# A two-stage kernel of one core: finish, norms, copies, key parts and masks at other steps, and the expert weights loaded behind the second stack

**Profile.** The page is one execution under the profiler, slowest core; times in us unless marked ns, Lnnn a source line. Parts: engine busy times, 40 slices in busy tenths (PEclk is TensorE's granted clock), DMA queues, the critical chain, the costliest instruction groups (busy, mean ns, idle before and its releaser), DMA issues.

```text
span 854.8 us, 16377 instructions
## 1 busy us (share of the span) xinstructions
PE 732.8 (86%) x5585; PEld 371.1 (43%) x5610; DVE 566.5 (66%) x1388; ACT 461.5 (54%) x935; POOL 489.8 (57%) x717
## 2 busy tenths in 40 slices
PE   3688889898989998878778899999998989899975
PEld 1224344444444444334333255555645555455421
DVE  4435646545555545447976688979888898688664
ACT  1456566566666666551033465556465565455682
POOL 4544537465656565764744655758567584355452
PEclk9789999999999999989657699999999999799975
DMA  2996657564756666622913232342433314312051
GB/s 80 125 140 77 81 69 74 90 79 81 89 78 78 81 80 82 84 44 69 194 33 48 92 49 100 112 130 80 115 125 95 124 72 118 128 69 97 35 148 49
DMA packets 73490, 76.83 MB, mean 90 GB/s; under 512 B 10473, under 2 KB 66146, under 8 KB 73408
## 3 DMA queue, kind: packets, MB, share of 16 engines
q1 hardware_dynamic: 68896, 70.75, 43.4%
q0 software_dynamic: 3552, 4.24, 1.9%
q10 hardware_dynamic: 960, 0.79, 0.8%
HBM read 13.37 MB, written 6.92 MB: 24 GB/s over the span
## 4 chain that ended last, share of the span: by engine, by line
PE 33%; POOL 14%; SPq 10%; issue 9%; DVE 8%; ACT 5%; DMA 3%; POOLq 0%; DVEq 0%; ACTq 0%
PE ring_mr_pv L1086 6%; SPq L735 6%; PE av_er L843 4%; POOL squares_experts L1910 3%; DVE ffn_stack L1706 3%; PE av_er L1067 3%; PE ring_mr_pv L1045 3%; PE misc L1135 3%; PE misc L1127 3%; SPq L637 2%; POOL q_stack_probs L2061 2%; ACT q_stack_probs L1313 2%; POOL parts_rows L1899 2%; PE ring_mr_pv L827 2%; PE misc L888 1%
## 5 line engine op out<-in xcount | busy, mean ns | idle before, releaser
L1184 ACT ACTIVATE squares_experts<-ring_mr_pv 128x512 f32<-128x512 f32 x320 | 182.2, 605 | 131.5 <-PE ring_mr_pv L827 128.7
L1313 ACT ACTIVATE q_stack_probs<-av_er 128x512 f32<-128x512 f32 x320 | 174.0, 596 | 140.6 <-PE av_er L1067 140.2
L1706 DVE TENSOR_REDUCE ffn_stack<-ring_mr_pv 128x1 f32<-128x512 f32 (+3 forms) x352 | 205.9, 632 | 14.7 <-PE ring_mr_pv L1045 12.5
L1910 POOL TENSOR_SCALAR_AFFINE_SELECT squares_experts<-squares_experts 128x640 f32<-128x640 f32 (+2 forms) x192 | 90.0, 499 | 121.6 <-ACT squares_experts L1184 121.6
L2061 POOL TENSOR_SCALAR_AFFINE_SELECT q_stack_probs<-q_stack_probs 128x512 f32<-128x512 f32 x128 | 82.2, 664 | 91.7 <-ACT q_stack_probs L1313 91.3
L827 PE MATMUL ring_mr_pv<-q_stack_probs,k_stack_tiles 96*128 96x512 bf16 (+3 forms) x512 | 111.5, 308 | 4.2 <-DVE prep_project L1390 4.2
L843 PE MATMUL av_er<-squares_experts,v_ones_stack 128*32 128x512 f32 (+3 forms) x1024 | 99.6, 462 | 9.7 <-POOL squares_experts L1910 9.7
L1041 PE MATMUL ring_mr_pv<-mask,ident_b 64*128 64x64 bf16 (+2 forms) x704 | 87.8, 214 | 10.0 <-DVE ffn_stack L1706 8.1
L827 PEld LDWEIGHTS ring_mr_pv<-q_stack_probs,k_stack_tiles 96*128 96x128 bf16 x512 | 46.0, 102 | 68.9 <-issue 29.2
L2103 POOL DMA_INDIRECT expert_out<-sg_tile_out,gate_route x39 | 42.4, 1088 | 26.2 <-DVE sg_tile_out L1761 19.4
L1041 PEld LDWEIGHTS ring_mr_pv<-mask,ident_b 64*128 64x128 bf16 x704 | 40.4, 97 | 33.4 <-DVE ffn_stack L1706 19.3
(11 more groups left out here) (225 smaller groups left out, 1403.4 us busy)
## 6 DMA issues: line engine op xcount, KB each, us to landing
k_stack_tiles<-squares_experts SPq DMA_DIRECT2D x39, 578.0 KB, 3.3
q_stack_probs<-parts_rows SPq DMA_DIRECT2D x90, 128.0 KB
k_stack_tiles<-parts_rows SPq DMA_DIRECT2D x90, 128.0 KB
prep_project<-prep_project SPq DMA_DIRECT2D x36, 64.0 KB
ffn_stack<-prep_project SPq DMA_DIRECT2D x36, 64.0 KB
x_all<-L_attn_hidden_states SPq DMA_DIRECT2D x8, 256.0 KB, 8.1
rows<-sg_tile_out SPq DMA_DIRECT2D x8, 256.0 KB, 2.3
squares_experts<-L_ffn_W SPq DMA_DIRECT2D x1, 2048.0 KB, 8.1
```

The source lines that it names most:

```text
L1184: nc.scalar.activation(squares[:, c % 2, slot], ring[:, n % RING], ACT.Square)\
L1313: nc.scalar.activation(probs[:, u % 2, group_at(n)].rearrange("p h q -> p (h q)"), er[:, n % ER], ACT.Exp, scale=EXP_SCALE).then_inc(exp_d ...
L1706: nc.vector.tensor_reduce(maxima[:, i, h0:h0 + heads], mr[:, (MB * b + n) % MR, 0:heads * keys].rearrange("p (h k) -> p h k", h=heads), AX ...
L1910: g.affine_select(out=view, in_=view, compare_op=ALU.is_ge, fill=0.0, base=0, pattern=pattern, channel_multiplier=-1).then_inc(masked1.sem, 1)
```

**Starting point.**

| what | value |
|---|---|
| time, median of 3 runs | 850.53 us (847.59 to 851.38) |
| the profiled execution's own time | 856.55 us |
| its span | 854.8 us |
| TensorE (PE) busy | 732.8 us, 86% |
| VectorE (DVE) busy | 566.5 us, 66% |
| GpSimd (POOL) busy | 489.8 us, 57% |
| ScalarE (ACT) busy | 461.5 us, 54% |
| granted TensorE clock, mean | 0.919 |

**Task.**

```python
# layer 0
xn = layernorm(x)
q, k, v = heads(xn @ Wq) * 0.25, heads(xn @ Wk), heads(xn @ Wv)      # 16 heads, 16 features, 8 values
o = sum_{s<=c} (q_c . k_s)**2 * v_s / (sum_{s<=c} (q_c . k_s)**2 + 1e-5)   # causal, squared scores
g = silu(ffn(xn))                                                    # int weights / 127, hidden 384, silu(gate)*up
x = x + (o @ Wo) * g
# layer 1
xn = layernorm(x)
q, k, v = rope(xn @ Wqa @ Wqb), rope(k of xn @ Wkva @ Wkvb), v of the same    # 16 heads of 8, 4 key heads
s = softmax(causal(q k^T / sqrt(8))) @ v @ Wout + bout
r = rmsnorm(xn) * rms_w                                              # router input
e, p = argmax, max of softmax(r @ gate_w.T)                          # top 1 of 8 experts
g = silu((silu(r @ W1[e] + b1[e]) @ W2[e] + b2[e]) * p)
x = x + s * g
```

**Patch.** The order of steps changes for the finish of layer 0, its statistics and norms, the last part of the split of xn, the sums and splits ahead of the second stacks, and the lists. GpSimd's masks are built in four pieces at steps 16, 21, 27 and 31 of turn 0, in place of all at step 1. In turn -1 VectorE splits the first keys (`split_first_keys`), and GpSimd no longer does; the first queries' stack waits only for the queries' parts. A memset and a power on GpSimd come before its first `inverse_std`. The expert weights are loaded at step 29 of turn 8, not at step 9, which in SyncE's order is behind the 24 transfers of the second stack (steps 17 to 28). ScalarE takes results before it squares.

```diff
--- before.py
+++ after.py
@@ -84,11 +84,12 @@
 ATTEND_AT = (3, 5, 7, 8)
 XN_AT, QK_AT, GATE_AT, UP_AT, DOWN_AT = 0, (2, 4, 19, 23), (7, 24, 27), (13, 26, 33), 36
 SMALL_AT, TURN_SMALL_AT, COMBINE_AT = (6, 8, 14, 16, 18), 27, 27
-SPLIT_XN_AT = 35
-V1_AT, OT1_AT, S1_AT, XN2_AT, LG_AT = 9, 15, 17, 29, 35
-PART1_AT, REST_AT, PARTS23_AT = (3, 5, 20, 24), (4, 6, 21, 25), (5, 7, 22, 26)
-STATS_AT, RSTD_AT, NORM_AT = 7, 8, 23
-FINISH_AT, STATS2_AT, RSTD2_AT, RMS_AT, NORM2_AT, ROWS_AT, WRITE_ROWS_AT = 18, 19, 20, 21, 25, 32, 36
+SPLIT_XN_AT, LAST_PART_AT = 34, 1
+V1_AT, OT1_AT, S1_AT, XN2_AT, LG_AT = 9, 15, 18, 30, 35
+PART1_AT, REST_AT, PARTS23_AT = (3, 5, 20, 24), (4, 6, 21, 25), (5, 12, 22, 26)
+STATS_AT, RSTD_AT, NORM_AT = 7, 13, 23
+FINISH_AT, STATS2_AT, RSTD2_AT, RMS_AT, NORM2_AT, ROWS_AT, WRITE_ROWS_AT = 19, 20, 21, 22, 27, 33, 36
+MASKS_AT = (16, 21, 27, 31)
 
 LOGIT_STEPS, EXP_AT, CUM_AT = (36, 37, 38, 39), 1, 2
 CHOICE_STEPS, RANK_AT, PLACE_AT = (0, 1, 11, 12, 13, 14, 15, 16), 10, (14, 16, 18, 21)
@@ -157,12 +158,12 @@
 
 EARLY = 2
 Q_AT, V_AT = (5, 7, 9), 13
-SUM_AT, PART1B_AT, SPLIT_AT, STACK_AT = (8, 10), (9, 11), (11, 16), 17
+SUM_AT, PART1B_AT, SPLIT_AT, STACK_AT = (10, 11), (11, 12), (12, 21), 17
 LATE_Q_AT, LATE_SUM_AT, LATE_STACK_AT = (16, 18, 21), (24, 25), 3
 LATE_PART1B_AT, LATE_SPLIT_AT = {False: (26, 27), True: (34, 35)}, {False: (26, 29), True: (34, 36)}
 O_LAST_AT, OT_AT, S_AT, SCALE_S_AT = 6, 9, 12, 15
 FIRST_TILE, LAST_TILE = STEPS + 2, STEPS * (B - 1) - 4
-TABLE_AT, LISTS_AT, FLOAT_AT, TURN_LISTS_AT, FETCH_FROM = 14, 18, 26, 27, 30
+TABLE_AT, LISTS_AT, FLOAT_AT, TURN_LISTS_AT, FETCH_FROM = 14, 24, 29, 30, 30
 GATHER, TX, TH, PRE, TANH, TM, TY, TADD, SEND, WEIGHTS = -12, 0, 3, 4, 5, 7, 9, 10, 14, 12
 Y_AT, Y_TANH_AT = 11, 17
 
@@ -483,6 +484,7 @@
         w2_sem = sem("w2_in")
         ident_done = sem("ident_done")
         half_done = sem("half_done")
+        pow_ready = sem("pow_ready")
         v_ones1_done = sem("v_ones1_done")
         nobody_done = sem("nobody_done")
         cum_zero = sem("cum_zero")
@@ -659,8 +661,7 @@
 
             def stack_first_queries():
 
-
-                wait_for(sp, part3_done, 0, 1)
+                wait_for(sp, part3_done, 0, 0)
                 for half in range(2):
                     for r, part in enumerate(Q_PART):
                         sp.dma_start(q_stack1[FD * r:FD * r + FD, 4 * half:4 * half + 4, :],
@@ -716,7 +717,7 @@
                     fill()
                 if batch(t - 1) and step == WRITE_ROWS_AT:
                     write_rows(t - 1)
-                if t == B and step == 9:
+                if t == B and step == STACK_AT + 12:
                     load_experts()
 
             def stack(b, n):
@@ -1253,8 +1254,11 @@
                 nc.scalar.activation(expd[:], shifted[:], ACT.Exp).then_inc(exp_logits_done.sem, 1)
 
             def first_step(t, step):
+                take_results(t, step)
                 if batch(t):
                     square(t, step)
+
+            def take_results(t, step):
                 if batch(t - 2) and step == EXP_AT:
                     exp_logits(t - 2)
                 if batch(t + 1):
@@ -1386,9 +1390,19 @@
                 i, g = QK[k]
                 wait_for(dve, part1_done, b, k)
                 if b > 0:
-                    wait_for(dve, part3_done, b - 1, k)
+                    wait_for(dve, part3_done, b - 1, max(k, 1))
                 nc.vector.tensor_tensor(rest[:, i, g], misc_bank_of("qk", b, k), parts[:, i, 0, g], ALU.subtract)\
                     .then_inc(rest_done.sem, 1)
+
+            def split_first_keys():
+
+                wait_for(dve, rest_done, 0, 1)
+                wait_for(dve, part2_done, 0, 0)
+                nc.vector.tensor_copy(parts[:, 1, 1, 0], rest[:, 1, 0]).then_inc(part2_done.sem, 1)
+                wait_for(dve, part2_done, 0, 1)
+                wait_for(dve, part3_done, 0, 0)
+                nc.vector.tensor_tensor(parts[:, 1, 2, 0], rest[:, 1, 0], parts[:, 1, 1, 0], ALU.subtract)\
+                    .then_inc(part3_done.sem, 1)
 
             def ffn_weights():
                 dve.wait_ge(w_sem, 5 * 16)
@@ -1629,12 +1643,14 @@
                 if batch(t + 1):
                     if step in REST_AT:
                         rest_of(t + 1, REST_AT.index(step))
+                    if t == -1 and step == REST_AT[1]:
+                        split_first_keys()
                 if batch(t + 1):
                     if step == SPLIT_XN_AT + 1:
                         xn_rest(t + 1)
-                    if step == SPLIT_XN_AT + 3:
-                        xn_part3(t + 1)
                 if batch(t):
+                    if step == LAST_PART_AT:
+                        xn_part3(t)
                     if step - 2 in GATE_AT:
                         gated(t, GATE_AT.index(step - 2))
                     if step - 1 in UP_AT:
@@ -1922,6 +1938,8 @@
                     wait_for(pool, rms_step, b, n - 1)
                 if n == 0:
                     wait_for(pool, rstd2_step, b, 1)
+                    if b == 0:
+                        pool.wait_ge(pow_ready, 2)
                     if b > 0:
                         wait_for(pool, choice, b - 1, 0)
                         wait_for(pool, rows_done, b - 1, NB - 1)
@@ -1955,32 +1973,40 @@
                 g.indirect_dma_start(token_list, bass.IndirectOffsetOnAxis(ap=pos[:, n:n + 1], axis=0),
                                      token[:, n:n + 1], None).then_inc(listed, 16)
 
-            def second_masks():
-
-
-
-
-                g.memset(mask[:], 0.0).then_inc(masks_done, 1)
-                g.memset(ident_b[:], 0.0).then_inc(masks_done, 1)
-                for tile_row in range(2):
-                    rows = slice(64 * tile_row, 64 * tile_row + 64)
-                    pool.wait_ge(masks_done, 2 + 4 * tile_row)
+            def second_masks(n):
+
+
+
+
+                if n == 0:
+                    g.memset(mask[:], 0.0).then_inc(masks_done, 1)
+                    g.memset(ident_b[:], 0.0).then_inc(masks_done, 1)
+                if n < 2:
+                    rows = slice(64 * n, 64 * n + 64)
+                    pool.wait_ge(masks_done, 2 + 4 * n)
+                    if n == 1:
+                        wait_for(pool, masked1, 0, 11)
                     for half in range(2):
                         g.affine_select(out=mask[rows, half], in_=mask[rows, half], compare_op=ALU.is_ge, fill=BIG,
                                         base=0, pattern=[[-1, 64]], channel_multiplier=1).then_inc(masks_done, 1)
                         g.affine_select(out=ident_b[rows, half], in_=ident_b[rows, half], compare_op=ALU.not_equal,
                                         fill=1.0, base=64 * half, pattern=[[-1, P]], channel_multiplier=1)\
                             .then_inc(masks_done, 1)
-                for tile_row in range(2):
-                    rows = slice(64 * tile_row, 64 * tile_row + 64)
-                    pool.wait_ge(masks_done, 10 + 3 * tile_row)
-                    for view, fill in ((mask[rows, 1], BIG), (ident_b[rows, 1, 0:64], 1.0), (ident_b[rows, 1, 64:P], 0.0)):
-                        g.affine_select(out=view, in_=view, compare_op=ALU.is_ge, fill=fill, base=62,
-                                        pattern=[[0, 64]], channel_multiplier=-1).then_inc(masks_done, 1)
-                pool.wait_ge(masks_done, 16)
-                g.iota(number[:], [[1, TILES]], base=0, channel_multiplier=0, allow_small_or_imprecise_dtypes=True)\
-                    .then_inc(masks_done, 1)
-                g.iota(token[:], [[P, B * NB]], base=0, channel_multiplier=1).then_inc(masks_done, 1)
+                    pool.wait_ge(masks_done, 6 + 4 * n)
+                elif n == 2:
+                    wait_for(pool, part3_done, 1, 3)
+                    for tile_row in range(2):
+                        rows = slice(64 * tile_row, 64 * tile_row + 64)
+                        pool.wait_ge(masks_done, 10 + 3 * tile_row)
+                        for view, fill in ((mask[rows, 1], BIG), (ident_b[rows, 1, 0:64], 1.0),
+                                           (ident_b[rows, 1, 64:P], 0.0)):
+                            g.affine_select(out=view, in_=view, compare_op=ALU.is_ge, fill=fill, base=62,
+                                            pattern=[[0, 64]], channel_multiplier=-1).then_inc(masks_done, 1)
+                    pool.wait_ge(masks_done, 16)
+                else:
+                    g.iota(number[:], [[1, TILES]], base=0, channel_multiplier=0, allow_small_or_imprecise_dtypes=True)\
+                        .then_inc(masks_done, 1)
+                    g.iota(token[:], [[P, B * NB]], base=0, channel_multiplier=1).then_inc(masks_done, 1)
 
             def first_step(t, step):
                 if step % SLOTS == 0:
@@ -1989,7 +2015,7 @@
                         mask_squares(b, c, 1)
                 if step % SLOTS == 5 and batch(t):
                     mask_squares(t, step // SLOTS, 0)
```

(9 more changed lines are left out.)

**Effect.** Change in run time: -3.5%.

The changed kernel takes 818.15 us (median of four runs, 816.97 to 820.03), the kernel before 849.06 us beside it (843.51 to 851.38). The ratio is 0.9647, 95% interval 0.9594 to 0.9700: 30.9 us less, twice what was forecast. The profiled executions lie further apart, 856.55 and 818.56 us, since that of before was the longest of its kernel; its TensorE ran at the lower of its two clock levels, 1.2 in place of 2.4 GHz, for 138 us of the span, that of after for 107 us. Some 7 us of what the two traces show apart is therefore not the change's.

What follows compares the result with a forecast made beforehand. The kernel was taken as one long program order, waiting mostly at start and hand-over. Terms 1.6 + 1 + 2.5 + 1 + 6.5 + 2.7 = 15.3 us, less some 2 us for nearly full VectorE, gave 837 us, range 829 to 845.

Steps and rivals of the forecast that it cites:

- later turns show few GpSimd waits: 1 us in sum: Later turns of stage one: TensorE's few waits on GpSimd go, 1 us in sum.
- The start: Before the first averages: quicker first power 1.6 us, earlier key transfers 1 us, work moved behind the first masks 2.5 us.
- The first term: Start: a power run in GpSimd's idle time makes the first needed power quicker, about 1.6 us on the path.
- The second term: Start: VectorE splits the first keys beside GpSimd's queries, so ScalarE's key transfers start about 1 us earlier.
- The third: Start: masks, two splits and a power moved behind TensorE's first needed mask give back about 2.5 us.
- The hand-over: Stage one to two: expert load behind the second stack, keys land near 432 us, two TensorE waits go, 6.5 us.
- The lists: Stage two: gather six steps later finds the token list ready; TensorE's wait behind it goes, 2.7 us.
- The rival's time, 855 us: Stage two: 17.6 us expert issue blocks third stack, rows, maxima; list late; waits only move. Chance of slower 0.04.

**Why the forecast was right in sign and too small.**

The forecast was 837 us (829 to 845) from 850.5 us; measured were 818.15 us against 849.06 us. Faster was right. The size was half of it, and the stretch that was to carry it gave nothing.

**The main cause is the order inside ScalarE's and GpSimd's streams in stage one, turn after turn.** In each step ScalarE squared a bank of scores and only then copied what TensorE had left for it in the two small banks; the square often waited for its scores, and the copy, whose input could be ready, stood behind it. TensorE then waited for the copy, or for VectorE's operation behind it, up to 1.3 us at a time. Taking the results first, alone, cut the time by 13.9 us (847.3 to 833.4 us); putting the squares first again in the changed kernel cost 11.4 us. GpSimd likewise made key parts and took a power ahead of the mask that TensorE needed; moving these two behind the mask, alone, gave 9.1 us (848.4 to 839.4 us), and undoing it in the changed kernel cost 9 to 10 us. Both together gave 24.7 of the 30.9 us. That ScalarE did not pass over a waiting square is what the trace of the kernel before shows at 185.74 us: the square had waited 0.89 us, and the copy, whose input was there by 185.48 us, began behind it at 186.23 us. The Trainium skill, TensorE: Matmul & The Clock Gate, section "Architectural detail: the array is 16× 32×32, not 1× 128×128", says the same of the queues: "ACT/DVE are strict FIFO". The trace agrees.

**Step that failed: "later turns show few GpSimd waits: 1 us in sum".** It looked for one engine's large waits, by TensorE's direct waits on GpSimd alone. Stage one has eight turns, and it became 25.4 us shorter in the profiled runs. The forecast had no term at all for ScalarE taking results before it squares, though the diff shows it and the rows were there: the page of before put 131.5 us of ScalarE's idle time ahead of its squares, and TensorE's list of waits had six small kinds, most of which came back in nearly every turn (the gate of f up to 0.9 us a turn, the copy of o up to 0.5 us, gated values up to 1.3 us), 17.3 us in sum. The short GpSimd term was too small as well: with the key parts and the power put back in the changed kernel, its stage one was 8.0 us longer.

**What the waits alone don't explain is the clock.** In stage one of the profiled runs TensorE was idle 15.3 us less and busy 10.1 us less for the same 2311 matmuls. The granted clock was at 1.2 GHz for 17.1 us of that stretch before, in four episodes, and for 3.4 us after, which makes up to 6.8 us of matmul time. In the 10 us ahead of the four falls TensorE was busy 8.2, 8.5, 8.8 and 7.9 us, against 8.9 us on the mean of the stretch. The Trainium skill, same page, section "What's actually happening", states that activity releases the throttle. The trace agrees only loosely: three of the four falls stand behind clearly less activity than the mean, but other 10 us with as little (7.9 us from 58 us on, 8.1 us from 148 us on) had no fall behind them. That the clock followed the gaps, and not chance, is not shown: the kernel with only the finish and the projection moved, no faster by its times, had 6.8 us at 1.2 GHz in stage one, and the mean granted clock of thirteen executions of the kernel before lay anywhere from 0.927 to 0.938. What taking the results first gives does not need the clock: stage one took 330.7 us with that alone and 343.4 us with the key parts and the power moved alone, both with 10.2 us at 1.2 GHz.

**The start was nearly right in size, in part by luck.** Forecast were 5.1 us, of a quicker first power (1.6), earlier key transfers (1) and the masks, two splits and a power moved behind TensorE's first mask (2.5). The first copy of averages came 7.5 us earlier, of which some 2 us are the trace's: with only the finish and the projection moved, and the same order up to that copy, it came at 51.17 us in place of 53.02 us.

The first term failed. The first power fell from 2.62 to 1.05 us, but not through the change: of the five kernels without an earlier power three took 1.05 us and two 2.62 us, and of the five with one, four took 1.05 us and one 2.69 us. The earlier power shows no effect.

The second term was right. The key transfers began at 16.62 to 16.91 us in the four changed kernels whose first power was quick, and at 17.95 and 18.08 us in the two kernels with a quick power and GpSimd's old order at the start: 1.0 to 1.5 us. Where only the key parts and the power were moved they began at 17.50 us.

The third was right in size. TensorE's first wait for the mask fell from 3.69 to 0.89 us. The key parts and the power did it, not the mask constants: with only these two moved the wait was 1.03 us, and with only these two put back in the changed kernel 3.11 us. An episode of 6.8 us at 1.2 GHz that began within that wait, worth up to 3.4 us, went too, which the forecast had not counted; the three other kernels with a long wait had 3.4 us there.

**The hand-over was wrong: 6.5 us forecast, 0.01 us measured.** The expert load was to leave the queue to the second stack. It did, and the stack was complete no earlier, 36.5 us after the last averages as before. The same change moved the split of the second batch's keys from step 16 to 21, in GpSimd's order behind a power that waits for VectorE's statistics; the last stack transfers hang on it, and VectorE waits a new 5.07 us for the same split. The forecast saw that split and placed the stack some 6 us too early, at 432 us by the clock of the trace before. Loading the experts early again in the changed kernel left 816.8 us, so the move of the load shows no effect there. With the splits early and the load late, the hand-over does get 3.5 us shorter, about half of the forecast; but the same steps delay a mask in turn 7 by about as much (TensorE waits 4.44 us for it, not 1.19 us), and the time stayed at 818.2 us. What the load's move would bring to the kernel before alone was not run.

**The lists were right.** The gather waited 0.92 us in place of 11.60 us, and TensorE's 2.72 us behind it are gone. From the second to the third copy of sums the changed kernel needs 12.89 us, the kernel before 16.65 us, and the kernel before with both orders changed 16.24 us: 3.4 us, forecast 2.7. All five kernels with the old place of the gather need 16.2 to 16.8 us there, and all five with the new one 12.9 us, whatever else was moved. The 3 to 5 us at the lower clock that the slower five have there are gone as well. No run had the lists alone.

**The rival's time, 855 us, was far off.** The expert load, 14.0 us in its new place, did come ahead of the third stack and the rows, and no stretch behind it became longer: past the fourth copy of sums the two kernels run within 0.2 us of each other for 347 us.

Of the 30.9 us, 24.7 are shown by the run with both orders changed. The last 6 us fit the lists (3.4 us) and what the start had left (the first averages 2.2 us earlier than in that run's trace, whose first power was a slow one); this is argued, not shown. The finish and norms at later steps were 2.2 us faster alone, which their interval does not tell from nothing (0.9942 to 1.0017).

**What to carry to other kernels.**

Where one engine serves a slow stream and also hands small results back to the bottleneck, put the handing back first in each step, and put all that nobody waits for behind what the bottleneck needs next. Multiply every short wait of the bottleneck by the turns it returns in before weighing it against one long wait: a list of waits of at most 1.3 us was worth more here than a 17.6 us queue of transfers. Before crediting an earlier transfer, find the last input that it needs, in the order after the change.

**What the runs showed of the hardware that was not expected.**

- The first power on GpSimd behind the variance took 1.05 us in seven of the ten traces and 2.62 or 2.69 us in three, with another power before it or without. What it was is not settled. A single trace made it look like a cost that an earlier power removes.
- The gather that needs the token list began 11.6 to 13.0 us behind the start of the last indirect write of that list in all ten traces. The change did not shorten this; it put other work of GpSimd into it, and the wait fell from 11.60 to 0.92 us.
- Stretches with equal work can differ by the clock alone: from the third to the fourth copy of sums the kernel before needs 16.40 us, and with only the key parts and power of stage one moved 13.28 us, with the same 115 matmuls; the former had 10.3 us at 1.2 GHz there, the latter 0.3 us. One profiled run must not be read for the gain of such a stretch.
